# Quarter-array masks and shifts, one-row key masks and expert results in token order, in a two-layer decoder kernel

## The chip, the cores and the metric

The kernel runs on one NeuronCore of a Trainium2 chip. The metric is the device time of one launch in microseconds. TensorE multiplies matrices, VectorE (DVE), ScalarE (ACT) and GpSimd (POOL) work on tiles in SBUF, and SyncE (SP) does nothing but start DMAs. Each engine follows its own instruction stream; they meet at semaphores.

## The reference

The input x is 32 sequences of 128 tokens of 128 numbers; 16 heads have 8 numbers each. Five attention blocks follow each other, each with a layer norm ahead and a residual sum behind, and two of them are followed by a mixture of experts:

```
x = x + L0_attn(norm(x))             # window of 64, causal
x = x + L0_xattn(norm(x), ctx)       # no mask
x = x + L0_ffn(norm(x))              # causal attention, then 16 experts, top 2, capacity 512 each
x = x + L1_attn(norm(x))             # causal, rope on q and k
x = x + L1_xattn(norm(x), ctx, mask) # key mask: scores - 1e30 * (1 - mask)
x = x + L1_ffn(x)                    # 8 experts, top 2, no capacity

scores = q k^T / sqrt(8);  attn = softmax(scores);  y = (attn v) Wo + bo
expert(e, x) = gelu(x W1[e] + b1[e]) W2[e] + b2[e]
out[token] = w1 * expert(e1, x) + w2 * expert(e2, x)
```

In the first mixture a token beyond an expert's capacity gets nothing from it.

## The kernel before

One item is one sequence. Items 0 to 31 run through the five attention stages in two segments, (L0_attn, L0_xattn, L0_ffn) and (L1_attn, L1_xattn), as one pipeline: in step n an engine does the part MIX or NORM of item n or n-1, PROJECT of n-2, ROW_MAX of n-3, KEYS of n-5, FINISH of n-6, and so on to SEND of n-11. The order of the work on each engine is that of the statements in its `body`; nothing else schedules. Most tiles have two buffers, some four.

**Scores.** ROW_MAX multiplies q by the masked keys with the queries on the output's partitions (`row_scores`, L444, two pairs of two quads of four heads, 1024 columns of PSUM a pair), adds the mask by a product of `ident_bf` and `masks`, and DVE takes the negative maximum (L850). DVE transposes negmax (L962), and SP writes it by four DMAs (L347) as the last row (127) of `shift`. KEYS then computes the transposed scores (`key_scores`, L463): a product of `steps_of` and `shift` puts mask and shift into `score` at once, the product of kT and q_rows is added, and ScalarE takes the exponential (L669). In L1_xattn the key mask is a product of `steps_of` rows, which DVE builds from `keyrow` for each item (L969).

**Experts.** In L0_ffn and L1_xattn a router picks two experts per token; POOL scatters the token's row to each expert's region of `expert_in` in DRAM (L1301). Behind each segment the experts run over tiles of 512 rows, 16 in the first and 23 in the second mixture: SP loads a tile, TensorE multiplies twice with gelu on ScalarE between them, DVE adds the bias into `rows_out`, and SP stores the tile in `expert_out` in expert order. POOL then gathers each token's two results (`gather`, L1206, two indirect DMAs an item) by an index that DVE copies for it (L1133), and DVE adds them with their weights (`mix`, L1138 and L1141). For the first mixture this is the first part of L1_attn's steps, for the second it is a loop of its own at the end, where SP also stores the result.

## Time and profile before

| | us |
|---|---|
| median of 3 runs (lowest, highest) | 1708.92 (1708.33, 1708.97) |
| profiled execution | 1709.74 |
| its span | 1707.8 |

Its stages, and the share of each that TensorE was busy:

| stretch | us from the start | PE busy of length | granted clock |
|---|---|---|---|
| L0_attn | 52 to 238 | 182.93 of 186 | 1.00 |
| L0_xattn | 243 to 404 | 154.89 of 161 | 1.00 |
| L0_ffn | 404 to 640 | 226.15 of 236 | 1.00 |
| experts, first | 679 to 819 | 124.47 of 140 | 0.93 |
| L1_attn | 834 to 1154 | 253.30 of 320 | 0.82 |
| L1_xattn | 1154 to 1396 | 241.35 of 242 | 1.00 |
| experts, second | 1435 to 1619 | 174.98 of 184 | 0.96 |
| last mix | 1619 to 1707.8 | 0 of 88.8 | 0.52 |

Over the whole span PE is busy 1425.5 us (83%), DVE 967.4 (57%), ACT 836.4 (49%), POOL 771.8 (45%). In the rows below, the time from the start comes first; "x4" is a run of four instructions; brackets at a row's end give the idle time ahead of it and what ended it. PE is the matmul side of TensorE, PEclk its granted clock as a share of full speed, SPq the DMA queue's issues on SP.

### The profile page before, as it was taken

What the parts mean: (1) busy time and instruction counts of PE and PEld (TensorE: products, weight loads), DVE (VectorE), ACT (ScalarE), POOL (GpSimd) and SP (SyncE); (2) the same over time, 40 slices, a digit from 0 to 9 for tenths busy, and PEclk for the clock granted to TensorE, in tenths of its full rate; (3) what the DMA queues carried; (4) which work ended last, traced back from release to release, by engine and by line L of the source; (5) the groups of instructions that cost most, each with busy time, mean ns of one, the idle gap of its engine ahead of it and who ended that gap; (6) DMA issues with size and microseconds to landing.
All of it is one profiled execution on the core that took longest, in us unless ns stands there. A gap on an engine that the chain in (4) does not pass through costs nothing. (4 is left out here: it accounts for less than half of the span.)

```text
span 1707.8 us, 43781 instructions
## 1 busy us (share of the span) xinstructions
PE 1425.5 (83%) x12804; PEld 875.2 (51%) x12804; DVE 967.4 (57%) x2558; ACT 836.4 (49%) x1870; POOL 771.8 (45%) x1410
## 2 busy tenths in 40 slices
PE   3999999999999992799577878889999993999900
PEld 1566655555555552577344445555555552777600
DVE  3666777777788882322355555557888874000132
ACT  1566666666766762444143444445656652544300
POOL 2444344444477876000355555553567664000076
PEclk8999999999999996899788888889999996999955
DMA  3111124433000001465100000000010002555422
GB/s 124 46 44 44 44 74 106 106 106 96 2 18 20 19 20 44 138 183 162 33 15 15 13 13 13 13 12 12 18 29 26 28 24 60 146 146 153 119 74 74
DMA packets 119980, 103.76 MB, mean 61 GB/s; under 512 B 33062, under 2 KB 97990, under 8 KB 119622
## 3 DMA queue, kind: packets, MB, share of 16 engines
q1 hardware_dynamic: 111686, 85.72, 18.0%
q0 software_dynamic: 8192, 16.79, 3.5%
q8 instruction: 50, 0.82, 0.2%
q14 instruction: 52, 0.43, 0.1%
HBM read 55.38 MB, written 46.14 MB: 59 GB/s over the span
## 5 line engine op out<-in xcount | busy, mean ns | idle before, releaser
L850 DVE TENSOR_REDUCE negmax<-rowmax 128x8 bf16<-128x1024 f32 x320 | 391.5, 1224 | 194.3 <-PE rowmax L435 193.0
L669 ACT ACTIVATE probs<-score 128x1024 f32<-128x1024 f32 x320 | 328.8, 1027 | 165.6 <-PE score L435 164.4
L1210 POOL DMA_INDIRECT moved<-expert_out,index x128 | 124.9, 976 | 460.4 <-DMA expert_out<-rows_out 329.9
L435 PE MATMUL out_bank<-probs,v_pair 128*32 128x128 f32 x5120 | 192.3, 296 | 2.3 <-issue 0.2
L435 PE MATMUL rowmax<-k_masked,q_bf 32*128 32x512 bf16 x640 | 126.4, 390 | 76.7 <-POOL k_masked L1273 74.8
L435 PE MATMUL score<-q_rows,kT 32*128 32x512 f32 x1280 | 183.0, 641 | 0.0
L1273 POOL TENSOR_TENSOR k_masked<-kT,quad_head 128x512 bf16<-128x512 f32 x160 | 172.4, 1077 | 23.5 <-ACT kT L750 17.8
L802 ACT ACTIVATE hidden<-score,pack 128x512 f32<-128x512 f32 x156 | 106.4, 687 | 149.2 <-PE score L435 148.6
L1236 POOL TENSOR_SCALAR vareps<-moments 128x1 f32<-128x1 f32 (+1 forms) x174 | 40.5, 233 | 301.2 <-DVE moments L924 247.8
L435 PE MATMUL score<-shift,steps_of 128*128 128x512 bf16 (+1 forms) x768 | 166.8, 347 | 7.8 <-DMA shift<-negmaxT 5.9
L435 PEld LDWEIGHTS out_bank<-probs,v_pair 128*32 128x32 f32 x5120 | 144.8, 117 | 32.1 <-issue 28.0
L1301 POOL DMA_INDIRECT expert_in<-r_x,dest x128 | 132.3, 1034 | 55.9 <-issue 47.6
L435 PE MATMUL score<-rowsT,pack 128*128 128x512 f32 x312 | 145.6, 611 | 3.6 <-issue 1.9
L1246 POOL TENSOR_TENSOR rstd<-vareps,neghalf 128x1 f32<-128x1 f32 (+1 forms) x174 | 110.5, 635 | 43.4 <-POOL vareps L1236 43.4
L724 ACT ACTIVATE o_sb<-out_bank 128x256 f32<-128x256 f32 x160 | 61.4, 383 | 139.2 <-PE out_bank L435 133.5
L764 ACT ACTIVATE xn<-x_all,negmr,rstd 128x128 f32 (+1 forms) x160 | 80.6, 504 | 99.5 <-POOL negmr L1250 99.1
L435 PEld LDWEIGHTS rowmax<-k_masked,q_bf 32*128 32x128 bf16 x640 | 31.5, 91 | 183.4 <-issue 163.4
L435 PE MATMUL rowmax<-masks,ident_bf 128*128 128x512 bf16 x384 | 120.8, 398 | 0.0
L435 PE MATMUL in_bank<-xT,weights 128*128 128x128 f32 x640 | 116.7, 315 | 0.0
L435 PEld LDWEIGHTS score<-shift,steps_of 128*128 128x128 bf16 x768 | 68.6, 98 | 72.2 <-issue 26.9
L435 PEld LDWEIGHTS in_bank<-xT,weights 128*128 128x128 f32 x640 | 103.9, 233 | 2.8
L980 DVE SCALAR_TENSOR_TENSOR q_rows<-in_bank,cols,quad_head 128x512 f32<-128x512 f32 x128 | 93.6, 731 | 10.8 <-ACT q_bf L755 9.7
(179 smaller groups left out, 2409.7 us busy)
## 6 DMA issues: line engine op xcount, KB each, us to landing
expert_in<-hidden SPq DMA_DIRECT2D x32, 520.0 KB
tile_rows<-expert_in SPq DMA_DIRECT2D x55, 256.0 KB, 3.6
pack<-in_pack SPq DMA_DIRECT2D x39, 320.0 KB, 3.1
shift<-negmaxT SPq DMA_DIRECT2D x640, 1.0 KB
pack<-in_pack SPq DMA_DIRECT2D x39, 258.0 KB, 3.0
expert_out<-rows_out SPq DMA_DIRECT2D x39, 256.0 KB, 3.2
expert_in<-hidden SPq DMA_DIRECT2D x32, 256.0 KB
ctxT<-in_ctx SPq DMA_DIRECT2D x64, 64.0 KB, 3.0
```

The costliest lines, as they stand in the source:

```text
L435: return pe.matmul(dst, lhsT, rhs, start=first, stop=last)
L669: act.activation(probs[:, kp, 2 * PER * pair:2 * PER * pair + 2 * PER, :].rearrange("p h q -> p (h q)"), score[:, 2 * pair:2 * pair + 2, : ...
L724: act.activation(o_sb[:, fp].rearrange("p j q -> p (j q)"), out_bank[:, 0:256], ACT.Copy) \
L764: act.activation(xn[:, ep, :], x_all[:, e, :], ACT.Identity, bias=negmr[:, 1 - ep, 0:1], scale=rstd[:, 1 - ep, 0:1]).then_inc(xn_done, 1)
L802: act.activation(hidden[:, p, f, 0:R], score[:, f, 0:R], ACT.Gelu, bias=pack1[:, p, F + f:F + f + 1]).then_inc(gelu_done, 1)
L850: dve.tensor_reduce(negmax[:, cp, 2 * PER * pair:2 * PER * pair + 2 * PER], rowmax[:].rearrange("p b (h k) -> p (b h) k", k=S), X_AXIS, AL ...
L980: dve.scalar_tensor_tensor(out=q_rows[:, a4], in0=in_bank[:, Q_COLS].unsqueeze(1).to_broadcast([128, PER, S]), scalar=cols[:, COL_BQ + an: ...
L1210: pool.indirect_dma_start(out=moved[l][:, p, k, :], out_offset=None, in_=eout[l], in_offset=bass.IndirectOffsetOnAxis(ap=index[l][:, p, k: ...
L1236: ins = pool.tensor_scalar(vareps[:, slot, which], moments[:, slot, which, 1], EPS, None, ALU.add)
L1246: ins = pool.tensor_tensor(rstd[:, slot, which], vareps[:, slot, which], neghalf[:, which], ALU.pow)
L1273: pool.tensor_tensor(k_masked[:, ap], kT[:, a4, :].unsqueeze(1).to_broadcast([128, PER, S]), head_of_row, ALU.mult).then_inc(k_masked_done, 1)
L1301: pool.indirect_dma_start(out=xin[layer_of[wn]], out_offset=bass.IndirectOffsetOnAxis(ap=dest[:, wp, q:q + 1].bitcast(U32), axis=0), in_=r ...
```

## The change

**Masks and shifts.** The mask products use quarters of TensorE's array (64 rows by 64 columns): a causal mask is the same triangle in two quarters and all or nothing in the others, so `masks`, `steps_of` and `shift` hold 64-row halves. The shift must stand in row 63 and row 127 of a half now, which takes six shift DMAs an item in L0_attn, L0_ffn and L1_attn. L0_xattn and L1_xattn use `shift_row`, one row in each quad of partitions, four DMAs, and products over one row; so do L1_xattn's key masks, with `keyrow` read by SP from a DRAM row that the setup writes. A pair is now quads (p, p+2). In these two stages scores wait for both exponentials first. The row maximum of pair 0 moves behind the layer norm's statistics on DVE.

**Expert results.** Each row in `expert_in` carries its token's place (129 numbers, r_x is written twice with it by ScalarE). DVE turns these into rows of `expert_out` in token order, unused rows into a trash area. POOL writes each tile by four indirect scatters instead of SP's store; SP reads an item's two results by one plain DMA (`fetch`) instead of POOL's two gathers; indices and their computation on DVE go (8 chained operations of the first mixture's, 13 of the second's). SP writes zeros to the first `expert_out` during L0_ffn. The setup has 15 more counted steps; the experts' loops are unrolled by four.

```diff
-        shift = sb("shift", [128, 2, H, S], BF16)
+        shift = sb("shift", [128, 2, 2, H // 2, S], BF16)
+        shift_row = sb("shift_row", [128, 2, PER, S], BF16)
...
+            def fetch(l, b, p):
+                apart(sp, (mix_done, B * l + b + 1 - len(gathered[l])))
+                sp.dma_start(moved[l][:, p].rearrange("p k d -> p (k d)"),
+                             of_token[l][bass.ds(b, 1)].rearrange("b p w -> (b p) w")).then_inc(gathered[l][p], 16)
...
+                    mn, m_, mg, mp = sequence(segment, n_, t, par, MIX)
+                    if mn == 3 and m_ is not None:
+                        if isinstance(m_, int) and m_ == 0:
+                            rows_are_back(0)
+                        fetch(0, m_, mp)
...
                         for quad in QUAD:
-                            sp.dma_start(shift[127:128, cp, :, quad],
-                                         negmaxT[quad.start:quad.start + H, cp, :]).then_inc(shift_in[cp], 16)
+                            row = negmaxT[quad.start:quad.start + H, cp, :]
+                            if cn in ROWED:
+                                sp.dma_start(shift_row[0:128:32, cp, :, quad], row).then_inc(shift_row_in[cp], 16)
+                                continue
+                            upto = 31 if STAGES[cn]["mask"] == "window" and quad.stop == S else 32
+                            sp.dma_start(shift[63:128:64, cp, 0, :, quad.start:quad.start + upto], row[:, 0:upto]) \
+                                .then_inc(shift_in[cp], 16)
+                            if quad.start >= 64:
+                                sp.dma_start(shift[63:128:64, cp, 1, :, quad], row).then_inc(shift_in[cp], 16)
+                    if e is not None and STAGES[n]["mask"] == "keys":
+                        if isinstance(e, int) and e == 0:
+                            sp.wait_ge(key_steps_in, 16)
+                        apart(sp, (score_ps, g - 3))
+                        sp.dma_start(keyrow[0:128:32, (par - NORM) % 4, :],
+                                     key_steps[:, bass.ts(e, S)].to_broadcast([4, S])).then_inc(key_in_sem[p], 16)
...
-                    a, p = item(t, par, 3, m["tiles"])
-                    if a is not None:
-                        apart(sp, (rows_out_done, base + a + 1))
-                        sp.dma_start(eout[l][bass.ts(a, R), :].rearrange("(r p) d -> p r d", p=128),
-                                     rows_out[:, p, 0:blocks, :]).then_inc(stored[p], 16)
-                steps(sp, 3, body, m["tiles"], 4)
+                steps(sp, 1, body, m["tiles"], 4)
...
+                    b, _ = item(t, par, 0)
+                    if b is not None:
+                        fetch(1, b, par)
+                    b, _ = item(t, par, 3)
+                    if b is not None:
+                        sp.wait_ge(mix_done, b + (B + 1))
+                        sp.dma_start(out[bass.ds(b, 1)].rearrange("b t d -> t (b d)"), x_all[:, b, :]) \
+                            .then_inc(written, 16)
+                rows_are_back(1)
...
-                st, quads = STAGES[n], (2 * pair, 2 * pair + 1)
+                st, quads = STAGES[n], (pair, pair + 2)
                 if pair == 0:
                     apart(pe, (k_masked_done, g + 1),
                               (q_bf_done, g + 1))
                     if st["mask"] == "keys":
-                        after(pe, keyrow_done, b + 1)
+                        pe.wait_ge(key_in_sem[p], (b // 2 + 1) * 16)
                 after(pe, max_done, 2 * g + pair)
-                for i in quads:
-                    ins = mm(rowmax[:, i % 2, :], q_bf[QUAD[i], p, :], k_masked[QUAD[i], p], last=st["mask"] is None)
-                for i in quads:
-                    if st["mask"] in ("window", "causal"):
-                        ins = mm(rowmax[:, i % 2, :], ident_bf[:], masks[:, int(st["mask"] == "causal"), :], first=False)
-                    elif st["mask"] == "keys":
-                        ins = mm(rowmax[:, i % 2, :], steps_of[:, ROW96, :],
-                                 steps_of[:, KEY_MASK + p4, :].unsqueeze(1).to_broadcast([128, PER, S]), first=False)
+                for a, i in enumerate(quads):
+                    ins = mm(rowmax[:, a, :], q_bf[QUAD[i], p, :], k_masked[QUAD[i], p], last=st["mask"] is None)
+                if st["mask"] in ("window", "causal"):
+                    for half in range(2):
+                        for a in range(2):
+                            rows = slice(64 * a, 64 * a + 64)
+                            ins = mm(rowmax[64 * half:64 * half + 64, a, :], ident_bf[rows, rows],
+                                     masks[rows, int(st["mask"] == "causal"), half, :].unsqueeze(1).to_broadcast([64, PER, S]),
+                                     first=False)
+                elif st["mask"] == "keys":
+                    for a, i in enumerate(quads):
+                        one = slice(32 * i, 32 * i + 1)
+                        ins = mm(rowmax[:, a, :], ones_bf[one, 0:S],
+                                 keyrow[one, p4, :].unsqueeze(1).to_broadcast([1, PER, S]), first=False)
                 ins.then_inc(rowmax_ps, 1)
...
-                    quads = (2 * pair, 2 * pair + 1)
-                    after(pe, exp_done, 2 * g + pair - 1)
-                    if st["mask"] == "window":
-                        for half, which in ((slice(0, 64), CAUSAL), (slice(64, 128), WINDOW_HI)):
-                            for i in quads:
-                                mm(score[:, i, :].rearrange("p (h q) -> p h q", q=S)[:, :, half], steps_of[:, which, :],
-                                   shift[:, p, PER * i:PER * i + PER, half], first=which == CAUSAL, last=False)
-                    elif st["mask"] == "keys":
-                        for i in quads:
-                            mm(score[:, i, :], steps_of[:, KEY_MASK + p4, :], ones_bf[:], last=False)
-                    else:
-                        for i in quads:
-                            mm(score[:, i, :], steps_of[:, CAUSAL if st["mask"] else NO_MASK, :],
-                               shift[:, p, PER * i:PER * i + PER, :], last=False)
+                    apart(pe, (exp_done, 2 * g + pair - 1))
+                    if st["mask"] in ("window", "causal"):
+                        for half in range(2):
+                            for a in range(2):
+                                rows = slice(64 * a, 64 * a + 64)
+                                to = score[64 * half:64 * half + 64, 2 * pair + a, :].rearrange("p (h q) -> p h q", q=S)
+                                src = shift[rows, p, half, PER * pair:PER * pair + PER, :]
+                                if st["mask"] == "window" and half == 0:
+                                    mm(to[:, :, 0:64], steps_of[rows, CAUSAL, :], src[:, :, 0:64], last=False)
+                                    mm(to[:, :, 64:128], steps_of[rows, WINDOW_LOW, :], src[:, :, 64:128],
+                                       first=False, last=False)
+                                else:
+                                    mm(to, steps_of[rows, CAUSAL, :], src, last=False)
+                if st["mask"] == "keys":
+                    for i in range(4):
+                        mm(score[:, bank[i], :], keyrow[one[i], p4, :], ones_bf[one[i], :], last=False)
+                elif not st["mask"]:
+                    for i in range(4):
+                        mm(score[:, bank[i], :], ones_bf[one[i], 0:S],
+                           shift_row[one[i], p].rearrange("o h q -> o (h q)"), last=False)
                 for i in range(4):
-                    ins = mm(score[:, i, :], kT[QUAD[i], p4, :], q_rows[QUAD[i], p4], first=False,
+                    ins = mm(score[:, bank[i], :], kT[QUAD[i], p4, :], q_rows[QUAD[i], p4], first=False,
                              last=st["mask"] != "keys")
                 if st["mask"] == "keys":
                     for i in range(4):
-                        ins = mm(score[:, i, :], steps_of[:, NO_MASK, :], shift[:, p, PER * i:PER * i + PER, :],
-                                 first=False)
+                        ins = mm(score[:, bank[i], :], ones_bf[one[i], 0:S],
+                                 shift_row[one[i], p].rearrange("o h q -> o (h q)"), first=False)
                 ins.then_inc(score_ps, 1)
...
-                    if c is not None:
-                        maximum(0)
-                    if mn == 3 and m_ is not None:
-                        fetch(0, m_, mp)
...
                         dve.bn_aggr(moments[:, rp, 1, :], r_stats[:, rp, :]).then_inc(r_aggr_done, 1)
+                    if c is not None:
+                        maximum(0)
...
-                            dve.tensor_scalar(steps_of[96:97, KEY_MASK + a4, :], keyrow[96:97, ap, :], BIG / SCALE,
-                                              -BIG / SCALE, ALU.mult, ALU.add).then_inc(keyrow_done, 1)
...
+                        dve.scalar_tensor_tensor(out=in_trash[:, par, :], in0=tile_rows[:, q, :, D], scalar=0.0,
+                                                 in1=trash[:, par, :], op0=ALU.is_equal, op1=ALU.mult).then_inc(in_trash_done, 1)
+                        after(dve, in_trash_done, base + d + 1)
+                        dve.tensor_tensor(out_row[:, par, :], in_trash[:, par, :], tile_rows[:, q, :, D], ALU.add) \
+                            .then_inc(out_row_done, 1)
...
-            def gather(l, b, p):
-                apart(pool, (mix_done, B * l + b + 1 - len(gathered[l])),
-                      (index_done, B * l + b + 1))
-                for k in range(2):
-                    pool.indirect_dma_start(
-                        out=moved[l][:, p, k, :], out_offset=None, in_=eout[l],
-                        in_offset=bass.IndirectOffsetOnAxis(ap=index[l][:, p, k:k + 1].bitcast(U32), axis=0)) \
-                        .then_inc(gathered[l][p], 16)
...
+            def experts(l):
+                m = MOE[l]
+                base = sum(x["tiles"] for x in MOE[:l])
+                def body(t, par):
+                    a, p = item(t, par, 0, m["tiles"])
+                    apart(pool, (out_row_done, base + a + 1),
+                          (rows_out_done, base + a + 1))
+                    for r in range(m["R"] // 128):
+                        pool.indirect_dma_start(
+                            out=eout[l], out_offset=bass.IndirectOffsetOnAxis(ap=out_row[:, par, r:r + 1].bitcast(U32), axis=0),
+                            in_=rows_out[:, p, r, :], in_offset=None).then_inc(stored[p], 16)
+                if l == 0:
+                    pool.wait_ge(rows_zero_in, 16 * B)
+                steps(pool, 0, body, m["tiles"], 4)
```

SP's stream in the loop of L0_attn, shift DMAs and the zero write of `expert_in` (from `hidden`), before:

```order
L258 UNCONDITIONAL_BRANCH
L258 ISA
L284 REGISTER_ALU
L347 DMA shift<-negmaxT 1x16x32 x4
L354 ISA
L354 DMA expert_in<-hidden 128x512
```

and after:

```order
L269 UNCONDITIONAL_BRANCH
L269 ISA
L295 REGISTER_ALU
L388 DMA shift<-negmaxT 2x8x32 x3
L391 DMA shift<-negmaxT 2x8x32
L388 DMA shift<-negmaxT 2x8x31
L391 DMA shift<-negmaxT 2x8x32
L403 ISA
L403 DMA expert_in<-hidden 128x516
```

Two more DMAs stand ahead of the zero write in each item, each 2 rows of 8 times 32 instead of 1 of 16 times 32.

TensorE's stream in the loop of L0_attn, from the shift part of the scores to the row maxima of pair 0, before:

```order
L284 ISA [waits shift_in0]
L435 MATMUL score<-shift,steps_of 128x4x64 [waits exp_done]
L435 MATMUL score<-shift,steps_of 128x4x64 x3
L435 MATMUL score<-shift,steps_of 128x4x64 [waits exp_done]
L435 MATMUL score<-shift,steps_of 128x4x64 x3
L435 MATMUL score<-q_rows,kT 128x512 x4
L284 REGISTER_ALU [waits k_masked_done,q_bf_done]
L435 MATMUL rowmax<-k_masked,q_bf 128x512 [waits max_done]
L435 MATMUL rowmax<-k_masked,q_bf 128x512
L435 MATMUL rowmax<-masks,ident_bf 128x512 x2
```

and after:

```order
L295 REGISTER_ALU [waits shift_in0]
L489 MATMUL score<-shift,steps_of 64x4x64 [waits exp_done]
L489 MATMUL score<-shift,steps_of 64x4x64 x3
L489 MATMUL score<-shift,steps_of 64x512 x2
L489 MATMUL score<-shift,steps_of 64x4x64 [waits exp_done]
L489 MATMUL score<-shift,steps_of 64x4x64 x3
L489 MATMUL score<-shift,steps_of 64x512 x2
L489 MATMUL score<-q_rows,kT 128x512 x4
L295 REGISTER_ALU [waits k_masked_done,q_bf_done]
L489 MATMUL rowmax<-k_masked,q_bf 128x512 [waits max_done]
L489 MATMUL rowmax<-k_masked,q_bf 128x512
L489 MATMUL rowmax<-masks,ident_bf 64x512 x4
```

The shift part is 12 instructions of quarter shape instead of 8 of full height, the masks four instead of two; what stands around them is in the same place.

DVE's stream in the loop of L1_attn, from the row maximum of pair 0 (or the mix) to the transpose of the maxima, before:

```order
L1133 COPY index<-source 128x2 [waits gathered0_1]
L1138 SCALAR_TENSOR_TENSOR x_all<-moved,weight,x_all 128x128 [waits gathered0_0,x_kept]
L1141 SCALAR_TENSOR_TENSOR x_all<-moved,weight,x_all 128x128 [waits mix_half]
L913 BN_STATS stats<-x_all 128x6 [waits mix_done,aggr_done]
L924 BN_AGGR moments<-stats 128x2 [waits xn_done,stats_done,negmr_done]
L947 TENSOR_TENSOR prod<-raw,rope 128x256 [waits rawq_done]
L951 TENSOR_TENSOR qT<-prod 128x128 [waits q_bf_done,qprod_done]
L850 TENSOR_REDUCE negmax<-rowmax 128x8 [waits rowmax_ps]
L962 STREAM_TRANSPOSE negmaxT<-negmax 128x32 [waits shift_in0,max_done]
L975 TENSOR_TENSOR q_rows<-qT,quad_head 128x512 [waits qT_done,score_ps]
```

and after:

```order
L1178 SCALAR_TENSOR_TENSOR x_all<-moved,weight,x_all 128x128 [waits gathered0_1,x_kept]
L1181 SCALAR_TENSOR_TENSOR x_all<-moved,weight,x_all 128x128 [waits mix_half]
L978 BN_STATS stats<-x_all 128x6 [waits mix_done,aggr_done]
L989 BN_AGGR moments<-stats 128x2 [waits xn_done,stats_done,negmr_done]
L920 TENSOR_REDUCE negmax<-rowmax 128x2x4 [waits negmaxT_done,rowmax_ps]
L1014 TENSOR_TENSOR prod<-raw,rope 128x256 [waits qT_done,rawq_done]
L1018 TENSOR_TENSOR qT<-prod 128x128 [waits q_bf_done,qprod_done]
L920 TENSOR_REDUCE negmax<-rowmax 128x2x4 [waits rowmax_ps]
L1024 STREAM_TRANSPOSE negmaxT<-negmax 128x32 [waits shift_in1,max_done]
```

The index copy is gone, and the maximum of pair 0, which stood one row above the first piece, now stands between the norm's moments and rope's prod.

## Rows read from the trace of the kernel before

**Rows 1.** Windows: length, busy PE, PEld, DVE, ACT, POOL, PEclk, DMA, GB/s.

```profile
243.00:404.00 161.00, 154.89 (x1682) 86.06 (x1683) 121.19 (x253) 106.73 (x254) 70.36 (x141) 1.00 0.41 107
...
834.00:1154.00 320.00, 253.30 (x1999) 154.60 (x1997) 181.53 (x421) 131.72 (x307) 174.79 (x248) 0.82 0.06 13
1154.00:1396.00 242.00, 241.35 (x2463) 134.13 (x2462) 199.25 (x574) 146.00 (x368) 146.39 (x301) 1.00 0.08 23
...
1619.00:1707.80 88.80, 0.00 (x0) 0.00 (x0) 26.26 (x97) 0.00 (x0) 60.43 (x64) 0.52 0.27 74
```

**Rows 2.** Timeline of PE in L0_attn: start, duration, line, operation, shapes, count.

```profile
150.66 1.04 PE L435 MATMUL score<-shift,steps_of 128*128 128x256 bf16 x8
151.62 1.14 PE L435 MATMUL score<-q_rows,kT 32*128 32x512 f32 x8
152.59 0.38 PE L435 MATMUL rowmax<-k_masked,q_bf 32*128 32x512 bf16 x2
152.90 0.61 PE L435 MATMUL rowmax<-masks,ident_bf 128*128 128x512 bf16 x2
153.34 0.27 PE L519 MATMUL in_bank<-ident,xn 128*128 128x128 f32 x1
...
156.82 1.04 PE L435 MATMUL score<-shift,steps_of 128*128 128x256 bf16 x8
```

**Rows 3.** Timeline of SP's DMA issues in L0_attn and at two stage ends.

```profile
158.31 2.43 SPq L347 DMA_DIRECT2D shift<-negmaxT  x4
...
238.91 3.20 SPq L347 DMA_DIRECT2D shift<-negmaxT  x4
...
399.18 2.44 SPq L347 DMA_DIRECT2D shift<-negmaxT  x4
```

**Rows 4.** Timeline of PE where it waited for those shifts to land.

```profile
243.28 1.04 PE L435 MATMUL score<-shift,steps_of 128*128 128x512 bf16 x4 [0.70 <-DMA shift<-negmaxT]
...
403.76 1.04 PE L435 MATMUL score<-shift,steps_of 128*128 128x512 bf16 x4 [0.30 <-DMA shift<-negmaxT]
```

**Rows 5.** Timeline of POOL in L0_ffn, the same operation in two successive items.

```profile
506.98 0.24 POOL L1236 TENSOR_SCALAR vareps<-moments 128x2 f32<-128x2 f32 x1
...
514.18 0.24 POOL L1236 TENSOR_SCALAR vareps<-moments 128x2 f32<-128x2 f32 x1
```

**Rows 6.** Timeline of POOL in L1_attn, first gather of two successive items.

```profile
1007.08 1.06 POOL L1210 DMA_INDIRECT moved<-expert_out,index  x1 [3.37 <-DVE index L1133]
...
1017.30 1.06 POOL L1210 DMA_INDIRECT moved<-expert_out,index  x1 [3.47 <-DVE x_all L1141]
```

**Rows 7.** Timeline of DVE at the end of L1_attn, row maximum of pair 1.

```profile
1144.01 1.21 DVE L850 TENSOR_REDUCE negmax<-rowmax 128x8 bf16<-128x1024 f32 x1
...
1151.99 1.21 DVE L850 TENSOR_REDUCE negmax<-rowmax 128x8 bf16<-128x1024 f32 x1
```

**Rows 8.** Timeline of PE, probs x V in L1_attn and at its end.

```profile
1005.07 1.80 PE L435 MATMUL out_bank<-probs,v_pair 128*32 128x128 f32 x32
...
1147.19 1.08 PE L435 MATMUL out_bank<-probs,v_pair 128*32 128x128 f32 x32
```

**Rows 9.** Timeline of POOL in the last stage.

```profile
1623.79 0.96 POOL L1210 DMA_INDIRECT moved<-expert_out,index  x1 [0.30 <-issue]
```

**Rows 10.** DMA view: name, queue, kind, count, KB each, median us to landing.

```profile
expert_out<-rows_out SPq DMA_DIRECT2D x39, 256.0 KB, 3.2
...
ctxT<-in_ctx SPq DMA_DIRECT2D x64, 64.0 KB, 3.0
```

**Rows 11.** Timeline of DVE in L1_xattn.

```profile
1253.00 0.62 DVE L969 TENSOR_SCALAR steps_of<-keyrow 1x128 bf16<-1x128 f32 x1
```

**Rows 12.** Timeline of DVE in the last stage.

```profile
1691.41 0.35 DVE L1138 SCALAR_TENSOR_TENSOR x_all<-moved,weight,x_all 128x128 f32 x1 [1.58 <-DMA moved<-expert_out,index]
```

**Rows 13.** Timeline of DVE in the setup.

```profile
16.18 2.36 DVE L1164 TENSOR_SCALAR shift<-ident 128x2048 bf16<-128x2048 f32 x2
18.58 1.29 DVE L1168 CAST shift<-probs 64x1024 bf16<-64x1024 f32 x2
```

252 lines of the change are left out of this document (124 added, 128 removed).

## Prediction

> **What bounds the kernel now.** I read the windows first, one per stage, then each engine's timeline over one item of the loop in each stage, then what ended the waits there. The windows [rows 1] give two kinds of stage. In L0_xattn and L1_xattn TensorE is busy 154.9 of 161 us and 241.4 of 242; in L1_attn it is busy 253 of 320 at a granted clock of 0.82, so something else paces it. In the last 88.8 us TensorE does nothing. The period of one item is then read from the same instruction in two successive items.
>
> In L0_attn it is 6.16 us, from one score<-shift group to the next [rows 2]. The shift part of the scores takes 0.96 (150.66 to 151.62), the masks of a pair 0.44 (152.90 to 153.34), their two key products 0.31. Behind TensorE stands a loop through SP that closes only every second item, because everything in it has two buffers: scores of item c-2 start (150.66), row maxima and negmaxT of item c follow, SP issues four shift DMAs at 158.31 for 2.43 us, 0.605 each [rows 3], they land, scores of item c start. The profile has no landing time for them, so I take it from the two places where TensorE waited for them: issues end at 242.11 and 401.62, TensorE starts at 243.28 and 403.76 [rows 3, 4], so 1.17 and 2.14 us. Today the loop is 7.65 + 2.43 + about 1.7 = 11.8 per two items against 12.3 of TensorE: nearly level. In L0_ffn POOL's loop is 7.20 [rows 5]. In L1_attn POOL's gather comes once in 10.2 us, after waits of 3.4 for DVE [rows 6]: gather, mix, norm, projection, rope, row maximum, next fetch of an index form one circle. The last items there have no gathers, and DVE comes round in 7.98 [rows 7].
>
> **Quarter masks and the six shift DMAs.** In the window stage eight full-array matmuls of 256 columns become 12 on quarter arrays; with four abreast their columns would take half the time, with none abreast over double. Nothing in the trace runs on 64x64 quarters. The nearest rows: the key product, eight passes over 32 rows, 512 columns each, takes 0.97 (151.62 to 152.59), 0.12 each, while the full-array ones of 512 columns take 0.22 in the masks [rows 2]. So row groups do run side by side, about two abreast. I take two and a half to three abreast for quarters: 0.6 us an item less in L0_attn, with bounds of 0.9 less and 0.5 more.
>
> At that place the Trainium skill speaks against the change ("TensorEngine Tiling (Array Packing)", section "Tiling Modes"): a change of tiling mode drains the array. Its section "Overview" gives up to 2x for each small dimension. The trace has such a change at each k_masked pair beside full-array work, and the pair takes 0.31 where 0.24 would be two abreast at 0.12 [rows 2]: some 0.1 for a change of mode, which would leave the 0.6 at 0.4.
>
> The gain can't be had whole. Six DMAs of 2x8x32 in place of four of 1x16x32, each still 16 short rows of the same size, so 0.605 each: 3.63. The loop in L0_attn becomes 7.65 less 0.45 of masks in it = 7.2, + 3.63 + landing 1.17 to 2.14 = 12.0 to 13.0 per two items: 6.0 to 6.5 each. I take 6.4 against 6.17: 31 x 0.2 = +6, bounds -20 (TensorE alone, 0.6 less) and +13. In L0_xattn 28 items take 160.5, 5.73 each [rows 4]. It keeps four DMAs and TensorE gets shorter, but DVE's row maximum of pair 0 now stands behind the statistics and comes later; the score loop is about 6.7 + 2.43 + 1.7 = 10.8, so 5.4; I take 5.45: 28 x -0.27 = -8, bounds -14 and 0. L0_ffn is under POOL's 7.20, whose work there is the same; only its first five items, before the router starts, follow the shift loop: 5.8 to 6.4, +3. Its 32 zero writes follow the shift issues on SP and have 3 us of slack an item.
>
> **Scatter and fetch.** In L1_attn 64 gathers on POOL and 32 index copies on DVE go; SP issues one DMA per item ahead of the shifts, which waits only for a mix two items back. The circle through POOL's queue opens. What is late next is DVE: raw from ScalarE, prod, qT, row maximum, 7.98 as in the tail [rows 7]; or the shift loop with six DMAs, 7.6 to 8.2. I take 7.95 against 10.13: 31 x -2.18 = -67, bounds 7.65 (-77) and, with the clock below, 9.5 (-18). TensorE's pv group took 1.80 there at 1005 us and 1.08 in the tail [rows 8]: the lower level of its clock in the one, the full one in the other. I take the full one, since a period of 7.95 leaves it less idle.
>
> In each expert tile four scatters on POOL replace one store. One costs 1.25 from issue to issue (0.96 and a gap of 0.30 [rows 9]), four 5.0, under the 7.45 in which a tile comes (184 us, 23 tiles and a lead-in), so within the loop they cost nothing: POOL did nothing else there. Behind the last tile they cost 5.0 before the last lands, for the store 3.2 [rows 10]. Ahead of L1_attn that is +5 with the first fetch (3.0 as ctxT [rows 10]) for the first gather. DVE's two small operations a tile stand in an engine that is mostly idle.
>
> **L1_xattn.** TensorE bounds it at 242/32 = 7.56 [rows 1]. Its one-row products (masks, steps, shift) replace full-array ones of the same columns; by the 0.12 above they take half: about 1.4 less, 6.2. DVE loses the copy of the key steps, 0.62 an item [rows 11], and is left with some 6.6 busy and short waits: 6.9; POOL has 6.8. So 6.95: 28 x -0.6 = -17, and the first four -0.7 each: -20, bounds -35 and 0 (no products abreast). Keyrow's DMA moves behind the shifts and is needed three items later.
>
> **The end.** From the last rows_out to the end 88.8 [rows 1]: 64 gathers of 1.25 [rows 9] are 80 of it. Now: scatters 5.0, landing 3.2, first fetch 3.4, then 32 items whose four buffers each turn in 3.4 of fetch, 0.8 of mix (two of 0.35 with a gap [rows 12]) and 0.7 of waits, 4.9/4 = 1.2: 39, and 2 for the last store. 52.6: -36, bounds -45 and -20 (1.7 an item if 192 KB an item crowd the queue).
>
> **Setup.** The shift buffers took 2.36 for two operations of 2048 columns and then 1.29 for two copies of 1024 [rows 13], 0.64 each. Now four of 1024 columns and eight of 512: 2.6 + 2.6 = 5.2, and some ten small ones, less what was hidden: +3, bounds 0 and +6.
>
> Sum: +3 +6 -8 +3 +5 -67 -20 -36 = -114. Against the profiled execution, 1709.74 (0.8 above the median of the runs), 1595.7; on the scale of the runs 1595. The likeliest's own range is 1578 to 1612.
>
> **Rivals.** (a) Quarters run nearly four abreast and the shifts land in 1.2 as at 243 us: L0_attn falls to 5.9 (-8 in place of +6), L0_xattn to 5.3 (-12), L1_xattn to POOL's 6.8 (-24), L1_attn to 7.65 (-77): 32 further, 1563. For it: the rows abreast. Against it: the landing of 2.14, and DVE's loops, level with it. By the skill's "up to 2x" for each of two dimensions the masks would cost a quarter, which ends in this same case, as the loops decide from there.
>
> (b) The clock stays low in L1_attn. Its TensorE then needs for pv 0.7 and for the projections 0.9 more in the circle raw, prod, row maximum: 1.6 an item, 31 x 1.6 = +50: 1645. For it: 0.82 granted now [rows 1], and less work for TensorE in each item after the change. Against: the tail at full clock with a period of 7.98.
>
> (c) Slower: a DMA's issue costs by the partitions it writes to, not by its short rows. With 1.21 in place of 0.605 each, the shift loop, which bounds or nearly bounds four stages, takes three (six DMAs) or two (four) times the 0.605 more per item. Stage by stage: L0_attn +56, L0_xattn +37, L0_ffn +35, L1_attn +56, L1_xattn +20 on the forecast: 1595 + 204, about 1800. It decides from 0.35 more each, where the sum of these reaches the 114. Against it: all the 2.43 for four show one rate, 3.20 only once when the queue was full [rows 3]. Nothing in the trace writes two partitions by such rows.
>
> (d) The gathers were hidden and L1_attn doesn't move (something else closes the circle at 10): 1662. Against it stands the tail [rows 7], so 0.04.
>
> **Chances.** Forecast 0.50, (a) 0.20, (b) 0.20, (c) 0.04, (d) 0.04, no case of these 0.02. 1555 to 1645 leaves out (c), (d), half of (b)'s spread and the low edge of (a): somewhat under 0.2. A change under 0.2% can't be told from none here. Slower by more is (c): 0.04; within 0.2% 0.01, for sums of misses; faster 0.95.
>
> **What would show it.** Shift DMAs at 0.6 each in groups of six; score to score 6.4 in L0_attn; in L1_attn no POOL gathers, DVE's pair 1 maximum every 7.95, granted clock above 0.9; L1_xattn at 6.95 with TensorE waiting in it; fetches every 1.2 at the end and 52 us from the last rows_out. A group of six at over 5 us, or pv at 1.8 through L1_attn, would make it wrong; so would quarters that take as long as the full-array masks, for L0_attn and L1_xattn alone, some 35 us.

## The result

The changed kernel takes 1563.7 us in the median (1562.8 to 1569.6), the one before 1709.0 beside it: a ratio of 0.916, 95% interval 0.913 to 0.918. The profiled execution has a span of 1562.7 against 1707.8, so 145 us went, where 114 were forecast. The time lies in the range of 1555 to 1645, but outside the likeliest's own 1578 to 1612 and beside rival (a)'s 1563; the stages show which steps led there. Some executions of four of the kernels run some per cent longer at a lower granted clock, and the medians, ratios and comparisons here leave them out.

DVE makes one transpose of negmax an item in every stage. From the first of one stage to the first of the next (in L0_ffn and L1_xattn to that stage's last, as the experts follow), in both traces:

| stage | before | after | change | forecast |
|---|---|---|---|---|
| up to the first | 39.1 | 41.3 | +2.2 | +3 |
| L0_attn | 198.8 | 190.7 | -8.1 | +6 |
| L0_xattn | 184.6 | 178.7 | -5.9 | -8 |
| L0_ffn | 214.4 | 211.1 | -3.3 | +3 |
| experts, start of L1_attn | 209.7 | 212.3 | +2.6 | +5 |
| L1_attn | 318.5 | 250.0 | -68.6 | -67 |
| L1_xattn | 231.8 | 200.4 | -31.4 | -20 |
| experts and last mix | 310.9 | 278.3 | -32.6 | -36 |

The windows of the kernel after, in the columns of [rows 1]: L0_attn, L1_attn, L1_xattn and the end.

```profile
53.00:222.00 169.00, 164.85 (x2141) 93.90 (x2135) 123.23 (x252) 109.14 (x253) 71.77 (x142) 1.00 0.13 46
...
822.00:1074.00 252.00, 207.78 (x2243) 113.65 (x2243) 190.65 (x393) 130.49 (x306) 105.41 (x190) 0.97 0.06 16
1074.00:1282.00 208.00, 186.99 (x2456) 112.97 (x2455) 177.09 (x535) 147.36 (x391) 144.89 (x298) 1.00 0.10 26
...
1503.00:1562.70 59.70, 3.98 (x36) 3.78 (x34) 23.77 (x66) 0.00 (x0) 7.65 (x8) 0.57 0.39 116
```

Only in L0_attn is TensorE still busy nearly throughout (164.85 of 169). In L1_attn its busy share is much as before, at a granted clock of 0.97 instead of 0.82. At the end the stretch is some 60 us long, POOL's 64 gathers are gone from it, and the few POOL instructions left are the last tiles' scatters.

TensorE in L0_attn, what answers to [rows 2]:

```profile
154.64 0.63 PE L489 MATMUL score<-shift,steps_of 64*64 64x256 bf16 x12
155.20 1.14 PE L489 MATMUL score<-q_rows,kT 32*128 32x512 f32 x8
156.32 0.39 PE L489 MATMUL rowmax<-k_masked,q_bf 32*128 32x512 bf16 x2
156.64 0.41 PE L489 MATMUL rowmax<-masks,ident_bf 64*64 64x512 bf16 x4
156.98 0.33 PE L587 MATMUL in_bank<-ident,xn 128*128 128x128 f32 x1
...
157.49 1.08 PE L489 MATMUL out_bank<-probs,v_pair 128*32 128x128 f32 x32
```

A quarter product is one on 64 rows by 64 columns of the array. The 12 of the shift part take 0.56 (154.64 to 155.20) where 0.96 stood, the four of the masks 0.34 where 0.44 stood. But the q_rows products behind the shift take 1.12 (0.97 before), and the two transposes and what follows them 0.51 (0.40 before): of 0.60 saved an item, 0.19 shows in the period of the items shown, 5.98 against 6.17. Over the 20 items in the middle of the stage it is 0.20, 6.02 against 6.22.

SP's shift DMAs in L0_attn, what answers to [rows 3]:

```profile
155.90 1.64 SPq L388 DMA_DIRECT2D shift<-negmaxT  x3
157.58 0.49 SPq L391 DMA_DIRECT2D shift<-negmaxT  x1
...
158.66 0.49 SPq L391 DMA_DIRECT2D shift<-negmaxT  x1
```

The six issues take 3.25 from 155.90 to 159.15, 0.54 each; I had taken 0.605 and 3.63.

TensorE in L1_xattn, with the one-row products:

```profile
1202.17 0.39 PE L489 MATMUL rowmax<-k_masked,q_bf 32*128 32x512 bf16 x2
1202.39 0.38 PE L489 MATMUL rowmax<-keyrow,ones_bf 1*128 1x512 bf16 x2
1202.70 0.44 PE L647 MATMUL out_bank<-ident,o_sb 128*128 128x128 f32 x2
...
1203.65 0.40 PE L489 MATMUL score<-ones_bf,keyrow 1*128 1x512 bf16 x4
1203.87 1.04 PE L489 MATMUL score<-q_rows,kT 32*128 32x512 f32 x8
```

Four one-row products over four row groups take 0.22 (1203.65 to 1203.87), in place of 0.95 for the four full-array ones.

### The profile page after: what moved, and what is told of

It is laid out like the page before. It is cut to its first block, busy times and chain, and to the rows that moved or that the text cites. A ratio compares the mean times of both kernels' runs of the same rounds, so it can differ in the third digit from the quotient of the medians.

```text
span 1562.7 us, 45963 instructions
## 1 busy us (share of the span) xinstructions
PE 1285.6 (82%) x13571; PEld 789.4 (51%) x13572; DVE 963.1 (62%) x2536; ACT 845.0 (54%) x1934; POOL 787.1 (50%) x1438
## 4 chain that ended last, share of the span: by engine, by line
PE 50%; issue 16%; POOL 11%; DVE 9%; ACT 5%; DMA 3%; SPq 2%; POOLq 1%; DVEq 1%; ACTq 0%
PE out_bank L489 16%; PE score L489 15%; PE in_bank L489 8%; PE rowmax L489 6%; DVE negmax L920 4%; POOL expert_in L1345 4%; POOL k_masked L1317 2%; ACT probs L738 2%; POOL rstd L1290 2%; PE in_bank L587 2%; DVE prod L1014 1%; PE rowmax L705 1%; PE out_bank L647 1%; PE in_bank L593 1%; DMA moved<-expert_out 1%
## 5 line engine op out<-in xcount | busy, mean ns | idle before, releaser
L1257 POOL DMA_INDIRECT expert_out<-rows_out,out_row x156 | 150.6, 966 | 185.8 <-issue 128.2
L1317 POOL TENSOR_TENSOR k_masked<-kT,quad_head 128x512 bf16<-128x512 f32 x160 | 166.3, 1039 | 125.3 <-ACT kT L819 120.7
L872 ACT ACTIVATE hidden<-score,pack 128x512 f32<-128x512 f32 x156 | 106.4, 687 | 149.7 <-PE score L489 148.9
L489 PE MATMUL out_bank<-probs,v_pair 128*32 128x128 f32 x5120 | 174.8, 277 | 6.1 <-issue 2.9
L489 PE MATMUL score<-q_rows,kT 32*128 32x512 f32 x1280 | 178.0, 625 | 0.0
L489 PEld LDWEIGHTS out_bank<-probs,v_pair 128*32 128x32 f32 x5120 | 133.4, 110 | 34.1 <-issue 22.0
L489 PE MATMUL in_bank<-xT,weights 128*128 128x128 f32 x640 | 102.0, 283 | 0.4 <-ACT attT L784 0.2
L489 PEld LDWEIGHTS score<-rowsT,pack 128*128 128x128 f32 x312 | 58.1, 197 | 63.6 <-issue 62.0
L489 PEld LDWEIGHTS in_bank<-xT,weights 128*128 128x128 f32 x640 | 86.8, 197 | 3.3 <-issue 1.2
L1169 DVE TENSOR_TENSOR rows_out<-in_bank,pack 128x512 f32<-128x512 f32 x20 | 13.8, 692 | 114.3 <-PE in_bank L489 114.3
L489 PE MATMUL rowmax<-masks,ident_bf 64*64 64x512 bf16 x768 | 80.6, 410 | 0.0
```

The lines of the kernel that those rows point to most:

```text
L489: return pe.matmul(dst, lhsT, rhs, start=first, stop=last)
L872: act.activation(hidden[:, p, f, 0:R], score[:, f, 0:R], ACT.Gelu, bias=pack1[:, p, F + f:F + f + 1]).then_inc(gelu_done, 1)
L1257: pool.indirect_dma_start(out=eout[l], out_offset=bass.IndirectOffsetOnAxis(ap=out_row[:, par, r:r + 1].bitcast(U32), axis=0), in_=rows_ou ...
L1317: pool.tensor_tensor(k_masked[:, ap], kT[:, a4, :].unsqueeze(1).to_broadcast([128, PER, S]), head_of_row, ALU.mult).then_inc(k_masked_done, 1)
```

## The experiments

In all of them the period given for a stage ("L0_attn 5.95") is the mean over the 31 intervals between DVE's transposes, from the profiled execution; by it the kernel before has 6.22, 5.72, 6.92, 10.08 and 7.48 in the five stages, the changed one 5.98, 5.57, 6.81, 7.88 and 6.47. Sums made of rows are those of single items.

**The two halves apart.** Scatter and fetch alone, with the maximum's new place and the old products:

```diff
-                            sp.dma_start(shift[63:128:64, cp, 0, :, quad.start:quad.start + upto], row[:, 0:upto]) \
-                                .then_inc(shift_in[cp], 16)
-                            if quad.start >= 64:
-                                sp.dma_start(shift[63:128:64, cp, 1, :, quad], row).then_inc(shift_in[cp], 16)
+                            sp.dma_start(shift[127:128, cp, :, quad],
+                                         negmaxT[quad.start:quad.start + H, cp, :]).then_inc(shift_in[cp], 16)
...
-                            ins = mm(rowmax[64 * half:64 * half + 64, a, :], ident_bf[rows, rows],
+                        ins = mm(rowmax[:, i % 2, :], ident_bf[:], masks[:, int(st["mask"] == "causal"), :], first=False)
```

> The kernel before with the second half of the change only: token places in expert_in, POOL's four scatters a tile, SP's fetch, and the row maximum of pair 0 behind the statistics; masks, shifts (four DMAs) and key steps as before. Theory A (the two halves add up, the gathers' circle alone held L1_attn): L1_attn falls from 10.08 us an item to about 8.0, the end by 33 us; the median comes to 1709 - 68 - 33 + 3 = about 1611, and the masks are worth the other 47. Theory B (L1_attn needed the shorter TensorE work too): with the full-array masks it stays at 8.5 or more an item, and the median is 1625 or more. The granted clock in L1_attn is above 0.9 by A.

Measured: 1608.3 us, ratio 0.941 (0.940 to 0.943). L1_attn goes to 7.87 an item, as in the whole change (7.88), L1_xattn stays at 7.49. A window of L1_attn, here and then in the changed kernel:

```profile
870.00:1090.00 220.00, 193.63 (x1849) 107.05 (x1875) 168.75 (x355) 115.50 (x272) 90.56 (x165) 1.00 0.06 16
```

```profile
850.00:1070.00 220.00, 184.09 (x2096) 101.77 (x2085) 167.91 (x351) 116.68 (x275) 90.43 (x165) 1.00 0.06 17
```

TensorE has more work than after the whole change (193.63 against 184.09 busy in 220), and the granted clock is 1.00 in both; the 0.97 above is that of a window that takes in the start of the stage. Theory A holds in that the shorter products have no part in L1_attn's gain. That the gathers' circle alone held the stage doesn't follow, since this kernel also has the maximum's new place.

The products alone, on the kernel before:

```diff
-                        ins = mm(rowmax[:, i % 2, :], ident_bf[:], masks[:, int(st["mask"] == "causal"), :], first=False)
+                            ins = mm(rowmax[64 * half:64 * half + 64, a, :], ident_bf[rows, rows],
+                                     masks[rows, int(st["mask"] == "causal"), half, :].unsqueeze(1).to_broadcast([64, PER, S]),
+                                     first=False)
...
-                            sp.dma_start(shift[127:128, cp, :, quad],
+                                sp.dma_start(shift[63:128:64, cp, 1, :, quad], row).then_inc(shift_in[cp], 16)
```

> The kernel before with the first half of the change only: quarter masks and shifts (six DMAs), one-row key masks; gathers on POOL, store by SP, pair 0 of the row maximum ahead of the statistics, as before. Theory A (halves add up): L0_attn about 6.0 an item, L1_xattn about 6.5, L1_attn unchanged at 10.1, the median about 1709 - 45 = 1664. Theory B (the shorter products help only where the gathers are gone, or the pair 0 move is what freed TensorE): under 25 us of gain, 1684 or more.

Measured: 1661.2 and 1670.6 us, two executions, too few and too far apart for a ratio; the first is the profiled one, with a span of 1659.3. By item: L0_attn 5.95, L0_xattn 5.59, L0_ffn 6.84, L1_attn 10.04, L1_xattn 6.53. The spans give 101.2 us for the one half and 48.5 for the other, 149.7 together against 145.1: the halves add up within the 9 us by which these two executions differ. With the gathers L1_attn has no settled order here: in the profile its intervals go from 8.3 to 12.3. Whether that makes the 9 us isn't shown.

**The place of the maximum of pair 0.**

```diff
+                    if c is not None:
+                        maximum(0)
                     if e is not None:
                         if en == 0 and isinstance(e, int) and e in (0, 3):
...
-                    if c is not None:
-                        maximum(0)
```

> The changed kernel with DVE's row maximum of pair 0 put back ahead of mix and statistics. Theory A (the move matters in L1_attn, where mix and norm stand at the head of the circle to rope, and costs a little in L0_xattn): L1_attn goes from 7.88 to about 8.3 an item (+13), L0_xattn from 5.57 to 5.45 (-4), the median about +9, 1573. Theory B (the position is free, since DVE has idle time either way): within 3 us of the changed kernel, 1564.

Measured: 1595.2 us, ratio 0.933 (0.931 to 0.935), so 31 us slower than the changed kernel: far more than either theory said. L0_xattn is the same (5.57), L1_attn 8.71 instead of 7.88 (+26). In L1_attn, first the window, then TensorE's probs x V in two successive items:

```profile
840.00:1090.00 250.00, 209.53 (x2102) 122.84 (x2103) 171.29 (x362) 120.50 (x280) 95.25 (x170) 0.88 0.06 16
```

```profile
953.68 1.08 PE L489 MATMUL out_bank<-probs,v_pair 128*32 128x128 f32 x32 [0.19 <-issue]
...
962.14 1.93 PE L489 MATMUL out_bank<-probs,v_pair 128*32 128x128 f32 x32 [0.16 <-issue]
```

The granted clock is 0.88 in the stage, where the changed kernel has 0.98 from its first transpose there to the next stage's (834 to 1084). The same group takes 1.08 in one item and 1.93 in the next. With the maximum ahead, mix, norm and rope come later, TensorE waits longer in an item, and its clock falls in some; which of the two starts it these runs don't separate. So the move, which the prediction had only as something that comes later in L0_xattn, is worth 26 us of L1_attn's 68, what it does to the clock included.

**Is L0_xattn held by the wait for both exponentials?**

```diff
                 for pair in range(2):
                     apart(pe, (exp_done, 2 * g + pair - 1))
...
+                    else:
+                        for i in (pair, pair + 2):
+                            mm(score[:, bank[i], :], ones_bf[one[i], 0:S],
+                               shift_row[one[i], p].rearrange("o h q -> o (h q)"), last=False)
...
-                elif not st["mask"]:
-                    for i in range(4):
-                        mm(score[:, bank[i], :], ones_bf[one[i], 0:S],
```

> The changed kernel where in L0_xattn and L1_xattn the one-row products of a pair go as soon as that pair's exponential is done, instead of all four behind both. Theory A (the circle score, exponential of pair 0, probs x V, o_sb, exponential of pair 1, score bounds L0_xattn at 5.6; only the q_rows products, which need both, follow, so little moves): L0_xattn -0.05 to 0 an item, the median within 3 us of 1564. Theory B (the wait for both is what ate the shorter products there): L0_xattn falls to about 5.3, L1_xattn by 0.1, together -10 us, 1554.

Measured: 1564.6 us, ratio 0.916 (0.913 to 0.918); L0_xattn 5.59, L1_xattn 6.48. Nothing moves: theory B falls. Theory A's number holds, but its circle wasn't tested (the one below fits better).

**Is L0_attn held by the shift DMAs?** Four an item, with the second halves' rows left as the first items of the stage wrote them, so that part of the shift is old:

```diff
-                            if quad.start >= 64:
+                            if quad.start >= 64 and isinstance(c, int) and c < 2:
                                 sp.dma_start(shift[63:128:64, cp, 1, :, quad], row).then_inc(shift_in[cp], 16)
```

> The changed kernel with four shift DMAs an item in the masked stages instead of six, from the third item of each on: the second halves' shift rows keep the values of the stage's first items. Theory A (the loop scores, row maximum, shift DMAs, landing, scores, over two items, bounds L0_attn at 5.98 and the first items of L0_ffn): two DMAs of 0.54 less give 0.54 an item in that loop, and TensorE with 5.6 of work takes over: L0_attn 5.6 (-11), first items of L0_ffn -2; L1_attn, which DVE's circle over rope bounds, stays at 7.9; in all -13 us, 1551. Theory B (TensorE and the exponential bound L0_attn, the DMAs are hidden): within 2 us of 1564.

Measured: 1560.9 us, ratio 0.913 (0.911 to 0.915). L0_attn 5.95, L1_attn 7.87: no stage moves by more than 0.03 an item. Theory A falls for six DMAs. And eight:

```diff
                                 sp.dma_start(shift[63:128:64, cp, 1, :, quad], row).then_inc(shift_in[cp], 16)
+                                sp.dma_start(spare[63:128:64, cp, :, quad], row).then_inc(shift_in[cp], 16)
```

> The changed kernel with eight shift DMAs an item in the masked stages: the two of the second halves are sent once more to a spare tile. Theory A (the shift loop bounds L0_attn): 1.08 more per two items, +0.54 an item, 31 items +17; the first items of L0_ffn +3 and its others 0 (POOL bounds them at 7.2); in L1_attn the loop becomes 7.24 + 0.5 + 4.3 + 1.5 per two items, still under 8.0 each: 0. In all +20, 1584. Theory B (the DMAs are hidden in L0_attn too): under +6.

Measured: 1584.9 us, ratio 0.927 (0.926 to 0.929); L0_attn 6.44. SP's issues, and the products that waited for such issues:

```profile
184.12 1.62 SPq L389 DMA_DIRECT2D shift<-negmaxT  x3
185.78 0.50 SPq L392 DMA_DIRECT2D shift<-negmaxT  x1
186.33 0.50 SPq L393 DMA_DIRECT2D spare<-negmaxT  x1
...
187.94 0.50 SPq L393 DMA_DIRECT2D spare<-negmaxT  x1
...
190.56 1.63 SPq L389 DMA_DIRECT2D shift<-negmaxT  x3
```

```profile
183.62 0.63 PE L491 MATMUL score<-shift,steps_of 64*64 64x256 bf16 x12 [0.69 <-DMA spare<-negmaxT]
...
189.83 0.63 PE L491 MATMUL score<-shift,steps_of 64*64 64x256 bf16 x12 [0.46 <-DMA spare<-negmaxT]
```

The last issue ends at 188.44 and TensorE starts at 189.83: 1.39 for the landing, which no row of the kernel before gave in a steady loop. From scores at 183.62 to the first issue at 190.56 it is 6.94. The eight issues take 4.32. So the loop is 6.94 + 4.32 + 1.39 = 12.65 per two items, 6.3, and that is the median interval. With six DMAs it is 6.94 + 3.25 + 1.39 = 11.6, 5.8: just under the 5.98 that L0_attn takes. Four and six leave the stage alike, so there the DMAs are hidden; at eight they decide.

**What holds L0_attn?** The row maximum's masks on the full array, everything else as changed:

```diff
-                            ins = mm(rowmax[64 * half:64 * half + 64, a, :], ident_bf[rows, rows],
-                                     masks[rows, int(st["mask"] == "causal"), half, :].unsqueeze(1).to_broadcast([64, PER, S]),
-                                     first=False)
+                        ins = mm(rowmax[:, a, :], ident_bf[:], full_masks[:, int(st["mask"] == "causal"), :], first=False)
```

> The changed kernel with the row maximum's masks as two full-array products a pair as before (window and causal stages), everything else as changed. Theory A: quarters run four abreast and a change of tile shape costs 0.1: the masks of a pair take 0.44 instead of 0.34, two pairs +0.2 of TensorE an item in the shift loop's path, half of that in the period as the loop spans two items and both pairs lie in it: L0_attn +0.1 to +0.2 (+3 to +6), L0_ffn and L1_attn 0; in all +3 to +7. Theory B (TensorE is hidden everywhere): 0.

Measured: 1569.0 us, ratio 0.919 (0.917 to 0.920); L0_attn 6.18, nearly all that the change had gained there, though the shift kept its quarters. This run can't tell TensorE's own sum from anything else, as two pairs of masks at 0.10 each are the same 0.20. But if that sum bounded the stage, the shift's 0.40 should show too, less what the products beside it grow by, and of the change's 0.24 in this stage (6.22 to 5.98) only 0.04 is left for it. So I looked for a circle in which the masks lie and the shift doesn't, and found one between TensorE and DVE: TensorE may start probs x V only when DVE has read the bank (`resid_done`); then come V, projections, key products and masks of pair 1; DVE takes their maximum, transposes, makes q_rows, rden, att and the residual. The changed kernel's circle, TensorE's rows and then DVE's:

```profile
151.51 1.08 PE L489 MATMUL out_bank<-probs,v_pair 128*32 128x128 f32 x32
...
154.05 0.44 PE L647 MATMUL out_bank<-ident,o_sb 128*128 128x128 f32 x2
```

```profile
154.17 1.23 DVE L920 TENSOR_REDUCE negmax<-rowmax 128x8 bf16<-128x1024 f32 x1 [1.21 <-PE rowmax L489]
...
156.86 0.28 DVE L948 TENSOR_TENSOR x_all<-x_all,out_bank 128x128 f32 x1
```

From probs x V (151.51) to the end of the masks (154.05) 2.54, to DVE's maximum 0.12, to the end of the residual (157.14) 2.97, to the next probs x V (157.49, shown above) 0.35: 5.98. Counted from probs x V to probs x V such legs add up to the period whatever bounds it, so the sum shows nothing by itself. What speaks for the circle is that no leg holds slack: TensorE's and DVE's rows in it follow each other without a gap, and the last hand-over is as short in kernels of different periods. The kernel before:

```profile
153.74 1.08 PE L435 MATMUL out_bank<-probs,v_pair 128*32 128x128 f32 x32
...
156.38 0.38 PE L578 MATMUL out_bank<-ident,o_sb 128*128 128x128 f32 x2
...
159.91 1.08 PE L435 MATMUL out_bank<-probs,v_pair 128*32 128x128 f32 x32
```

```profile
156.58 1.23 DVE L850 TENSOR_REDUCE negmax<-rowmax 128x8 bf16<-128x1024 f32 x1 [1.25 <-PE rowmax L435]
...
159.28 0.28 DVE L879 TENSOR_TENSOR x_all<-x_all,out_bank 128x128 f32 x1
```

2.64 + 0.20 + 2.98 + 0.35 = 6.17. Its TensorE looked saturated, but the same circle had no slack either. And with the full masks in the changed kernel:

```profile
156.04 1.08 PE L490 MATMUL out_bank<-probs,v_pair 128*32 128x128 f32 x32 [0.19 <-ACT probs L735]
...
158.24 0.60 PE L490 MATMUL rowmax<-full_masks,ident_bf 128*128 128x512 bf16 x2
158.68 0.38 PE L644 MATMUL out_bank<-ident,o_sb 128*128 128x128 f32 x2
...
162.20 1.07 PE L490 MATMUL out_bank<-probs,v_pair 128*32 128x128 f32 x30 [0.16 <-ACT probs L735]
```

```profile
158.88 1.23 DVE L917 TENSOR_REDUCE negmax<-rowmax 128x8 bf16<-128x1024 f32 x1 [1.42 <-PE rowmax L490]
...
161.57 0.28 DVE L945 TENSOR_TENSOR x_all<-x_all,out_bank 128x128 f32 x1
```

2.64 + 0.20 + 2.97 + 0.35 = 6.16. The brackets at probs x V name ScalarE's probs. But by the kernel that product waits for the exponentials of its own item, and for the one at 156.04 the last of these had ended at 152.90; what ended at 155.81, shortly before it, is an exponential of the next item. Over the 21 or 22 items from 90 to 225 us the last leg has a median of 0.35 in each of these three kernels, and 0.67 in the one with eight shift DMAs, where the other loop decides. Of the whole change only pair 1's masks lie in the circle, 0.10 shorter, and DVE starts 0.08 sooner behind them. L0_xattn has no masks there: 2.29 + 0.02 + 2.98 + 0.37 before and 2.29 + 0.01 + 2.97 + 0.34 after (medians), 5.66 and 5.63, which is why the middle of that stage hardly moved (5.72 and 5.63 over 20 items).

This foretells something: quarters for these masks alone, on the scatter half.

```diff
-                        ins = mm(rowmax[:, i % 2, :], ident_bf[:], masks[:, int(st["mask"] == "causal"), :], first=False)
+                            ins = mm(rowmax[64 * half:64 * half + 64, a, :], ident_bf[rows, rows],
+                                     masks[rows, int(st["mask"] == "causal"), half, :].unsqueeze(1).to_broadcast([64, PER, S]),
+                                     first=False)
```

> The kernel with the scatter half alone, and of the masks only the row maximum's (window, causal) on quarters; shift full-array with four DMAs, key masks as before. Theory C (L0_attn is bound by one circle of TensorE and DVE: probs x V, projections, key products and masks of pair 1, then DVE's maximum of pair 1, transpose, q_rows, rden, att, residual, then probs x V again; of the whole change only pair 1's masks lie in it): L0_attn goes from 6.19 to 5.98 an item as in the full change, the median from 1608.3 to about 1601, and the shift's quarters are worth nothing there. Theory B (TensorE's own sum bounds it, 0.6 shorter with 0.4 given back in the products beside the quarters): the shift's 0.96 stays, L0_attn stays at 6.1 or more, 1605 to 1608.

Measured: 1602.0 us, ratio 0.937 (0.936 to 0.939); L0_attn at 6.02 (median 6.01) against 6.20 with the scatter half alone. Theory C's 1601, with the shift's 0.96 untouched. So the masks' quarters alone give 0.18 of the 0.22 an item, and the shift's quarters the other 0.04, though they take 0.40 off TensorE's work (0.25 with the 0.15 by which the q_rows products grow). So the rival, TensorE's own sum, doesn't bound the stage.

**Opening the circle.** DVE makes q_rows while it waits for pair 1:

```diff
+                    if a is not None and not STAGES[an]["rope"]:
+                        after(dve, q_ps, ag + 1)
+                        dve.scalar_tensor_tensor(
+                            out=q_rows[:, a4],
...
                     if c is not None:
                         maximum(1)
...
-                            after(dve, q_bf_done, ag + 1)
-                            dve.scalar_tensor_tensor(
-                                out=q_rows[:, a4],
...
+                            after(act, q_rows_done, ag + 1)
```

> The changed kernel where, in the stages without rope, DVE makes q_rows (0.72) before the maximum of pair 1, in time in which it waits for TensorE, and ScalarE reads the projections after it. Theory C (that circle bounds L0_attn at 5.98 and L0_xattn at 5.63): it gets shorter by 0.72 less what of q_rows doesn't fit ahead, some 0.1; the shift loop, (7.3 + 3.24 + 1.0) / 2 = 5.8, comes next in L0_attn (-5), in L0_xattn the shift loop or TensorE at 5.2 to 5.4 (-7 to -12); L0_ffn and L1_xattn are POOL's but for their first items (-1 to -3). In all -13 to -20 us, 1544 to 1551. Theory B (TensorE or the exponential bounds both stages): 0, or slower by 2 to 5 as kT waits for q_rows.

Measured: 1565.1 us, ratio 0.916 (0.914 to 0.917): no gain. DVE's rows in L0_attn:

```profile
152.32 0.75 DVE L1021 SCALAR_TENSOR_TENSOR q_rows<-in_bank,cols,quad_head 128x512 f32<-128x512 f32 x1 [1.07 <-PE in_bank L489]
152.99 1.22 DVE L921 TENSOR_REDUCE negmax<-rowmax 128x8 bf16<-128x1024 f32 x1
...
154.54 0.26 DVE L933 RECIPROCAL rden<-out_bank 128x16 f32<-128x16 f32 x1
```

The circle did get shorter: q_rows stands ahead, and the median from the residual to probs x V goes from 0.35 to 0.82, so TensorE no longer waits for DVE there. But L0_attn falls only to 5.91 and L1_xattn pays 0.14 an item (6.60). Something else bounds L0_attn 0.1 below the circle; which it is, these runs don't show. That the circle bounded L0_attn rests on three things: the masks lie in it and move the period, the shift doesn't lie in it and hardly moves the period, and the last leg grows only when something else bounds the stage. That opening it would give 0.2 or more was wrong.

**The last loop.** The stores of the result on ScalarE's queue:

```diff
-                        sp.wait_ge(mix_done, b + (B + 1))
-                        sp.dma_start(out[bass.ds(b, 1)].rearrange("b t d -> t (b d)"), x_all[:, b, :]) \
+                        act.wait_ge(mix_done, i * 4 + (B + 1 + u))
+                        act.dma_start(out[bass.ds(i * 4 + u, 1)].rearrange("b t d -> t (b d)"), x_all[:, i * 4 + u, :]) \
```

> The changed kernel with the last loop's stores of the result issued on ScalarE's queue instead of SP's. Theory A (SP's stream of one fetch and one store, 0.63 each with the branch every four items, 1.38 an item, bounds the last loop): the period falls to DVE's 1.2 or below (two mixes of 0.35 with gaps), 32 x -0.2 to -0.35 = -6 to -11 us, 1553 to 1558. Theory B (the fetch's landing with four buffers bounds it, 2.0 + waits): within 2 us of 1564.

Measured: 1550.4 us, ratio 0.908 (0.906 to 0.909), 13 us under the changed kernel and the fastest of all. SP in the last loop of the changed kernel, then DVE in this one, the first mix of an item and of the eighth after it:

```profile
1545.05 0.34 SPq L359 DMA_DIRECT2D moved<-expert_out  x1
1545.73 0.35 SPq L473 DMA_DIRECT2D out<-x_all  x1
1546.45 0.34 SPq L359 DMA_DIRECT2D moved<-expert_out  x1
```

```profile
1535.51 0.35 DVE L1179 SCALAR_TENSOR_TENSOR x_all<-moved,weight,x_all 128x128 f32 x1 [0.25 <-DMA moved<-expert_out]
...
1542.87 0.35 DVE L1179 SCALAR_TENSOR_TENSOR x_all<-moved,weight,x_all 128x128 f32 x1 [0.23 <-issue]
```

A fetch and a store took SP 1.40 together; without the store an item takes (1542.87 - 1535.51) / 8 = 0.92. DVE's two mixes take 0.81 of it where they follow each other without a wait, and waits of 0.2, for a fetch or with no releaser shown, the rest. Theory A, with more than it forecast.

> The two edits together: q_rows ahead of the maximum of pair 1, and the last loop's stores on ScalarE's queue. They lie in different stages, so the gains add: 1550.4 (the stores alone) and whatever q_rows early gives in the run beside this one, by theory C 1531 to 1538, by theory B 1550.

Both edits: 1553.0 us, ratio 0.909 (0.907 to 0.910). Within 3 us of the stores alone; q_rows early adds nothing here either.

**POOL's small copies.** On top of the stores:

```diff
-                        pool.tensor_copy(kept[:, w, 0:CHOICE.start], r_row[:, (par - SEND) % 4, 0:CHOICE.start])
-                        pool.tensor_copy(kept[:, w, CHOICE], topi[:, wp, 0:2]).then_inc(r_kept, 1)
+                        act.activation(kept[:, w, 0:CHOICE.start], r_row[:, (par - SEND) % 4, 0:CHOICE.start], ACT.Copy)
+                        act.activation(kept[:, w, CHOICE], topi[:, wp, 0:2], ACT.Copy).then_inc(r_kept, 1)
```

> The kernel with the last loop's stores on ScalarE's queue, and besides POOL's two small copies a router item (scores and choices into kept, about 0.13 each from start to start) moved to ScalarE. Theory P (POOL's queue alone bounds the full items of L0_ffn at 7.2 and of L1_xattn at 6.7, it has no idle time there): each item gets 0.27 shorter, 22 items and 20 items, -11 us on 1550.4, 1539. Theory D (DVE, which has no idle time either in L1_xattn, bounds that stage): L0_ffn gains its -6, L1_xattn nothing, 1544. Theory E (ScalarE's wait for the placed sums holds its row norms and exponentials back): 1550 or more.

Measured: 1552.6 us, ratio 0.909 (0.906 to 0.912); L0_ffn 6.81 and L1_xattn 6.48, as before. POOL in L0_ffn, the changed kernel and then this one:

```profile
488.10 0.18 POOL L1340 CAST dest<-r_row 128x2 int32<-128x2 f32 x1
...
489.11 1.10 POOL L1345 DMA_INDIRECT expert_in<-r_x,dest  x1 [0.55 <-issue]
```

```profile
508.71 0.18 POOL L1347 CAST dest<-r_row 128x2 int32<-128x2 f32 x1
509.74 1.09 POOL L1350 DMA_INDIRECT expert_in<-r_x,dest  x1 [0.85 <-POOL dest L1347]
```

From the cast of `dest` to the scatter that reads it, it is 1.01 with the two copies between and 1.03 without. They had cost nothing. The time is theory E's, but its cause isn't seen in these rows. So this run doesn't tell whether POOL or DVE bounds the later items of L1_xattn: neither engine waits for another there in its 6.7, and that stays open.

## Why the prediction was right, and where it was not

Of the 31 us between the forecast and the measured time L0_attn has 14, L1_xattn 11 and L0_ffn 6; the other stages miss by 3.4 at most, in both directions.

- **Scatter and fetch, L1_attn: right in size, half right in cause.** 7.88 an item for 7.95 forecast. The rows fit the bound named, ScalarE's raw, DVE's prod, row maximum; no run opens it. DVE in the changed kernel:

```profile
1006.48 0.69 DVE L1014 TENSOR_TENSOR prod<-raw,rope 128x256 f32<-128x256 f32 x1 [1.02 <-ACT raw L814]
...
1007.57 1.21 DVE L920 TENSOR_REDUCE negmax<-rowmax 128x8 bf16<-128x1024 f32 x1
```

  DVE waits 1.02 for raw ahead of prod, in an item of 8.0, as in [rows 7]. But the step gave the whole gain to the gathers and left out that the maximum's new place is needed for it (+26 us without); that it came out at 7.88 is in that part luck.
- **The clock, rival (b), didn't come:** 0.98 in the stage, with a period near the tail's. The run with the early maximum, at 0.88, shows that it was a near thing.
- **L0_attn: the failed step is "the loop in L0_attn becomes 12.0 to 13.0 per two items".** It is 11.6 (issue 0.54 instead of 0.605, 1.39 for the landing, 6.94 instead of 7.2), so it doesn't decide. The step under it failed too: I took TensorE for the other bound, since it was busy throughout. The bound was the circle through DVE, which gives 0.19, not 0.6, for the quarters. -8 instead of +6.
- **L0_xattn: "I take 5.45"** is 5.57 to 5.59: nothing of the change lies in its circle, and the maximum's later place, which the step named, costs nothing there (5.57 with it ahead). Of the -6, the 20 intervals in its middle give under 2; the rest comes from its ends. L0_ffn's first items run at 5.7, not the 6.4 that the same over-sized loop had given.
- **L1_xattn: "the first four -0.7 each"** is the mis-sized term. The later items came as forecast: the last 21 intervals give 17.7 (6.74 an item, for 6.95), where 17 were forecast for 28 items. But the first ten gave 13.7, where 2.8 were forecast for the first four. In the second to the fifth the period fell by 1.5, from 7.16 to 5.67, about L0_xattn's, as one-row products take a quarter, four abreast, and not half: 0.22 for 0.95, twice an item. Even the 1.4 of "they take half" would have given 5.8 there. -31 for -20.
- **Quarters abreast.** Four quarter masks of 512 columns take 0.34, less than the 0.44 of two full ones. The Trainium skill ("TensorEngine Tiling (Array Packing)", "Tiling Modes") says that a change of mode drains the array. The trace agrees in that a change costs time: the k_masked pair takes 0.32 ahead of quarter masks, and 0.22 in L1_xattn (1202.17 to 1202.39) ahead of one-row products, so 0.10. The section "Overview" of that page of the Trainium skill has a speedup of up to 4x for a dimension of 32 or less; 0.22 for 0.95 is 4.3x, about that.
- **The end:** 55.0 from the last rows_out (DVE, 1507.01 to 1507.70) against 52.6, by misses that cancel in part. The scatters took 7.0 and not 5.0, as the last tile's stand behind those of the one before; landing and first fetch took 3.6, to the first mix at 1518.31, and not 6.6. Then the loop took 44.4 and not 41: its period was 1.4 and not 1.2, as SP issues both DMAs of an item; I had counted buffers and not SP's own time.
- **Rival (a)** has the time (1563) and the four abreast, but its 5.3 for L0_xattn and 7.65 for L1_attn didn't come; L1_xattn gave more than it said. Rival (c) fell with the shift DMAs' rows: to two and four partitions they stand 0.54 to 0.57 apart.

## What to carry to other kernels

An engine that is busy 98% of a stage may still not bound it: follow one item round through every engine that it needs. Any such round adds up to the period, so look for the one without slack, whose hand-overs stay as short when the period changes, and test it by a change that lies in it alone. Once it is opened, the next bound may stand close behind (here 0.1). A change in two parts can be run as two halves; here their gains added up within the noise. Where executions of one half differ by 9 us, a smaller interplay can't be seen. Look at what else SP does once transfers are moved to it.

## What the hardware showed beyond that

- Shift DMAs of 2x8x32 take SP 0.54 each, those of 1x16x32 0.605 [rows 3], those of 4x4x32 0.57 (four in 2.26 at 1204.55, L1_xattn): up to four destination partitions don't make them dearer.
- In L0_attn DVE starts on pair 1's maximum 0.12 to 0.13 after TensorE turns from quarter masks to the next product, 0.20 to 0.21 with full ones, in every kernel here in which DVE waits for them.
- An indirect scatter starts 1.0 after the cast that makes its indices, with or without POOL work between.
- Four scatters a tile cost the experts' loop nothing (the second loop's 23 tiles span 159.4 from the first rows_out to the last in the kernel before and 159.5 in the changed one), but the last two tiles come 3.6 apart (DVE's rows_out at 1503.44 and 1507.01), and POOL takes 5.0 each.
